# A bias row moved to TensorE, a later wait, and loads three turns ahead in the gather passes of a graph network

**Profile.** The page is one execution under the profiler, slowest core; times in us unless marked ns, Lnnn a source line. Parts: engine busy times, 40 slices in busy tenths (PEclk is TensorE's granted clock), DMA queues, the critical chain, the costliest instruction groups (busy, mean ns, idle before and its releaser), DMA issues. The chain is left out here.

```text
span 4721.7 us, 74901 instructions
## 1 busy us (share of the span) xinstructions
PE 3318.6 (70%) x20670; PEld 2606.0 (55%) x20670; DVE 3129.2 (66%) x13028; ACT 2444.0 (52%) x7163; POOL 3171.2 (67%) x3630
## 2 busy tenths in 40 slices
PE   1266985666999999999996665666877878831111
PEld 0023664555888888888885554663445657721111
DVE  2277997998888888888885775772223434544554
ACT  0002775776888888888885552114545643311111
POOL 6403767775888888888886664655656646656776
PEclk6598998999999999999998887888999989965555
DMA  0003653554222222222222443445657766732322
GB/s 21 4 1 99 186 174 134 194 194 165 71 77 75 75 78 77 78 77 77 75 77 66 129 133 101 135 128 164 226 187 240 267 212 205 219 118 82 94 90 75
DMA packets 311878, 575.84 MB, mean 122 GB/s; under 512 B 69502, under 2 KB 97975, under 8 KB 311466
## 3 DMA queue, kind: packets, MB, share of 16 engines
q1 hardware_dynamic: 235178, 443.56, 27.9%
q0 software_dynamic: 76288, 127.51, 10.0%
HBM read 301.23 MB, written 271.14 MB: 121 GB/s over the span
## 5 line engine op out<-in xcount | busy, mean ns | idle before, releaser
L561 POOL DMA_INDIRECT rows<-state,rows_of_src x588 | 556.9, 947 | 384.5 <-issue 154.8
L843 DVE TENSOR_TENSOR_SCAN x<-same,x,ps 128x512 f32<-128x512 uint8 x336 | 428.8, 1276 | 316.2 <-PE ps L1356 208.2
L1356 PE MATMUL ps<-ident,rows 128*128 128x128 f32 x1372 | 288.0, 317 | 448.1 <-ACT rows L1132 208.3
L1115 ACT ACTIVATE yTa<-ps 128x512 f32<-128x512 f32 x392 | 232.9, 594 | 590.2 <-PE ps L1338 338.0
L561 POOL DMA_INDIRECT rows<-lap,rows_of_lap x392 | 383.3, 978 | 218.4 <-issue 109.0
L1356 PEld LDWEIGHTS ps<-ident,rows 128*128 128x128 f32 x1372 | 202.5, 165 | 498.3 <-issue 336.1
L1120 ACT ACTIVATE sd<-mv,consts 128x4 f32<-128x4 f32 x588 | 174.7, 297 | 545.0 <-DVE mv L855 173.6
L644 POOL DMA_INDIRECT lk<-node_table,look_idx x392 | 386.3, 985 | 91.2 <-issue 74.7
L1494 PE MATMUL ps<-V,hT 128*128 128x128 f32 x3136 | 402.0, 281 | 5.7 <-ACT hT L1245 5.7
L1132 ACT ACTIVATE rows<-rows,lap_w 128x128 f32<-128x128 f32 (+1 forms) x784 | 269.6, 419 | 251.5 <-DMA rows<-lap,rows_of_lap 187.8
L959 DVE BATCH_NORM_STATS2 bn<-y 128x6 f32<-128x128 f32 x1764 | 378.3, 275 | 23.2 <-POOL y L596 23.1
(11 more groups left out here) (259 smaller groups left out, 9426.6 us busy)
## 6 DMA issues: line engine op xcount, KB each, us to landing
state_h<-hb SPq DMA_DIRECT2D x98, 512.0 KB
xin<-in_x_dram SPq DMA_DIRECT2D x196, 256.0 KB
out_dram<-outb SPq DMA_DIRECT2D x196, 256.0 KB
xe<-state SPq DMA_DIRECT2D x147, 256.0 KB
state<-outb SPq DMA_DIRECT2D x98, 256.0 KB
state<-oe SPq DMA_DIRECT2D x98, 256.0 KB
h_pre<-hb SPq DMA_DIRECT2D x49, 512.0 KB
rows<-in_edge_attr_10x_dram SPq DMA_DIRECT2D x48, 320.0 KB
```

Of the source, the lines that this page charges most:

```text
L561: gp.indirect_dma_start(out=dest[:, at, k, 0:width], out_offset=None, in_=table_, in_offset=bass.IndirectOffsetOnAxis(ap=index[:, c:c + 1] ...
L843: v.tensor_tensor_scan(t[0:np_, g.b].rearrange("p k d -> p (k d)"), same[0:np_, 512 * g.c:512 * g.c + 512], ps[0:np_, bk + g.b, :], t[0:np ...
L1356: i = t.transpose(bank(g.b)[:, k, :], rows[:, g.r, k, 0:P], ident[:, :])
```

**Timings so far.**

| | before |
|---|---|
| time, median of three (lowest, highest) | 4731.75 us (4730.0, 4743.02) |
| profiled execution: its time, its span | 4723.52 us, 4721.7 us |
| mean granted clock of TensorE, share of full | 0.867 |
| busy: TensorE, VectorE, GpSimd, ScalarE | 70%, 66%, 67%, 52% of the span |
| DMA | 575.84 MB, 122 GB/s mean |
| last waits, share of the span: TensorE, GpSimd, VectorE, ScalarE | 12%, 7%, 6%, 2% |

**Reference program.**

```python
# layer 2: mean-like neighbour sum, weighted by edges
neigh = segment_sum(x[src] * edge_weight[:, None], dst)
ws = segment_sum(edge_weight, dst)
rst = (x @ W_self.T + b_self + (neigh / max(ws, 1)[:, None]) @ W_neigh.T + b_neigh) / 2
x = layernorm(x + rst)
# layer 3
x = layernorm(x + relu(x @ w_s + segment_sum((x @ w_n)[src], dst)))
# layer 4: two Chebyshev convolutions with K = 3, 128 -> 256 -> 128
lap = lambda h: segment_sum(w[:, None] * h[src], dst)
cheb = lambda h, W, b: h @ W[0] + lap(h) @ W[1] + (2 * lap(lap(h)) - h) @ W[2] + b
x = layernorm(x + cheb(relu(cheb(x, W1, b1)), W2, b2))
```

**Change tried.** In L1 the bias row is now added on TensorE: a matmul with one row of ones and one row of the bias opens each accumulation of the own product. ScalarE copies that bank to SBUF (own_kept) at the head of its next turn, and VectorE reads the copy instead of adding the bias. In T1 the wait for the transposed rows (yTa) moves from ahead of both parts of the first product to ahead of the second part. In T2 the stored products are loaded three turns ahead into four buffers, where it was one turn ahead into two.

```diff
--- before.py
+++ after.py
@@ -180,7 +180,7 @@
         xe, oe = (sb(n, [P, RING, 4, P]) for n in ("xe", "oe"))
         agg_a, agg_b, gb_in = x3, x3b, y0
         hTs = (hT, u2)
-        pre_in = (y0, x3b)
+        pre_in = (y0, x3b, xin, outb)
 
         ps = ctx.enter_context(nc.psum_tensor("ps", [P, 8, 512], F32))
 
@@ -220,7 +220,7 @@
         out_scattered = transfer("out_scattered", RING, LU=4)
         x_in = transfer("x_in", nodes=1)
         xe_in = transfer("xe_in", RING, L1=1, L2=1, T1=1, LH=1, LU=1)
-        pre_arrived = transfer("pre_arrived", T2=1)
+        pre_arrived = transfer("pre_arrived", RING, T2=1)
         x3_in = transfer("x3_in", LU=1)
         rows_in = transfer("rows_in", RING, L1=4, L2=4, T1=4, T2=4, LH=4, LU=4)
         tail_in = sem("tail_in")
@@ -247,7 +247,7 @@
             signal(n, "tgt0") for n in ("same_made", "ew_put", "ws_turned", "ws_taken", "ws_max"))
         weighed = signal("weighed", "L1 T1 T2 LH LU")
         carried = signal("carried", {p: 2 if p in ("tgt0", "LH") else 1 for p in AGG})
-        step = signal("step", {"tgt0": 2, "L1": 2, "L2": 1, "LU": 3})
+        step = signal("step", {"tgt0": 2, "L1": 1, "L2": 1, "LU": 3})
         off_e = signal("off_e", "tgt0")
         bn_e, mv_e = signal("bn_e", "tgt0 L1 L2 LU"), signal("mv_e", "tgt0 L1 L2 LU")
         rs_e = signal("rs_e", "L1 L2 LU")
@@ -262,7 +262,7 @@
         softplus, ln_e = signal("softplus", {"tgt0": 4}), signal("ln_e", "tgt0")
         sd_e = signal("sd_e", "tgt0 L1 L2 LU")
         turned_kept = signal("turned_kept", "L1 L2 T1")
-        u_kept = signal("u_kept", "LH")
+        u_kept, own_kept = signal("u_kept", "LH"), signal("own_kept", "L1")
         lap_kept, pre_kept = signal("lap_kept", "T1"), signal("pre_kept", "T1")
         near_kept = signal("near_kept", "T2")
 
@@ -391,15 +391,15 @@
                     if not g.inside(QUADS):
                         return
                     if p == "T2":
-                        pre_added.wait(sp, p, g, back=2)
-                        sp.dma_start(flat(pre_in[g.b]), one(h_pre, g)).then_inc(pre_arrived.of(g), 16)
+                        pre_added.wait(sp, p, g, back=RING)
+                        sp.dma_start(flat(pre_in[g.r]), one(h_pre, g)).then_inc(pre_arrived.of(g), 16)
                     if p == "LU":
                         step.wait(sp, p, g, back=2, k=3)
                         sp.dma_start(gb_in[:, g.b], quad_of(state3, g)).then_inc(x3_in.of(g), 16)
 
                 def turn(g):
                     state_load(g.less(-3))
-                    more_load(g.less(-1))
+                    more_load(g.less(-3 if p == "T2" else -1))
                     g = g.less(LATE[p])
                     if not g.inside(QUADS):
                         return
@@ -424,7 +424,8 @@
                 enter(sp, p)
                 for c in range(3):
                     state_load(Turn(c))
-                more_load(Turn(0))
+                for c in range(3 if p == "T2" else 1):
+                    more_load(Turn(c))
                 run_turns(QUADS, LATE[p], turn)
                 if store is not None:
                     oe_st.wait_all(sp, p)
@@ -890,7 +891,7 @@
                         first_product.wait(dve, p, g)
                         pre_arrived.wait(dve, p, g)
                         h_turned.wait(dve, p, g, back=2)
-                        v.tensor_tensor(flat(hTs[g.b]), ps[:, 6:8, :].rearrange("p n c -> p (n c)"), flat(pre_in[g.b]), ALU.add)\
+                        v.tensor_tensor(flat(hTs[g.b]), ps[:, 6:8, :].rearrange("p n c -> p (n c)"), flat(pre_in[g.r]), ALU.add)\
                             .then_inc(pre_added.sem, 1)
                     if p == "tgt0" and g1.inside(QUADS):
                         ws_taken.wait(dve, p, g1)
@@ -914,15 +915,15 @@
                         moments(g)
                     elif p == "L1":
 
-                        own, near = SELF[g.b], NEIGH[g.b]
+                        near = NEIGH[g.b]
                         product.wait(dve, p, g)
-                        stepped(v.tensor_tensor(y3[:, 0], bank(own), all4(b1c[:, :]), ALU.add), g, 1)
+                        own_kept.wait(dve, p, g)
                         out_made.wait(dve, p, g, back=2)
                         for k in range(4):
                             c = 4 * g.c + k
-                            i = v.scalar_tensor_tensor(y1[:, g.b, k, :], bank(near)[:, k, :], winv[:, c:c + 1], y3[:, 0, k, :],
+                            i = v.scalar_tensor_tensor(y1[:, g.b, k, :], bank(near)[:, k, :], winv[:, c:c + 1], y3[:, g.b, k, :],
                                                        ALU.mult, ALU.add)
-                        stepped(i, g, 2)
+                        stepped(i, g, 1)
                         moments(g)
                     elif p == "L2":
 
@@ -1161,6 +1162,10 @@
 
                 def turn(g):
                     g1, g2, g3 = g.less(1), g.less(2), g.less(3)
+                    if p == "L1" and g1.inside(QUADS):
+                        product.wait(act, p, g1)
+                        step.wait(act, p, g1, back=2)
+                        a.activation(y3[:, g1.b], bank(SELF[g1.b]), ACT.Copy).then_inc(own_kept.sem, 1)
                     if p not in ("T1", "LU"):
                         weigh(g.less(-2))
                     if p == "tgt0":
@@ -1377,8 +1382,10 @@
                         own, near = SELF[g.b], NEIGH[g.b]
                         turned_kept.wait(pe, p, g)
                         step.wait(pe, p, g, back=2)
-                        for k in range(4):
-                            t.matmul(bank(own)[:, k, :], yTa[:, k, :], A1[:, :], start=True, stop=True)
+                        own_kept.wait(pe, p, g, back=2)
+                        for k in range(4):
+                            t.matmul(bank(own)[:, k, :], ones[0:1, :], b1c[0:1, :], start=True, stop=False)
+                            t.matmul(bank(own)[:, k, :], yTa[:, k, :], A1[:, :], start=False, stop=True)
                             i = t.matmul(bank(near)[:, k, :], q[k], wn_c[:, :], start=True, stop=True)
                         i.then_inc(product.sem, 1)
                     if p == "L2":
@@ -1392,9 +1399,10 @@
                         lap_kept.wait(pe, p, g, back=1)
                         turn4(p, g, lap_turned, agg_a[:, g.b], 2)
                         pre_kept.wait(pe, p, g, back=2)
-                        turned_kept.wait(pe, p, g)
                         for j in range(2):
                             for n, (w, r) in enumerate(((Gm1, agg_a[:, g.b]), (G02, yTa[:, :, :]))):
+                                if n == 1:
+                                    turned_kept.wait(pe, p, g)
                                 i = t.matmul(ps[:, HALVES[g.b][j], :], w[:, j * P:(j + 1) * P], r.rearrange("p k d -> p (k d)"),
                                              start=n == 0, stop=n == 1)
                         i.then_inc(first_product.sem, 1)
```

**Predicted.** No engine was taken as full in the three passes; each turn ends on a chain between engines. With no gain counted in L1, 4732 - 20 (T1) - 20 (T2) = 4692 us, range 4645 to 4745.

**Outcome.** The edit cost 3.5% of the run time.

| | before | after |
|---|---|---|
| time, median of 8 runs each (lowest, highest) | 4732.28 us (4723.74, 4743.66) | 4900.12 us (4896.93, 4906.41) |
| ratio, with its 95% interval | 1 | 1.0353 (1.034 to 1.0365) |
| span of the profiled execution | 4721.7 us | 4896.0 us |
| mean granted clock of TensorE | 0.867 | 0.834 |

What follows compares the result with a forecast made beforehand.

Steps and rivals of the forecast that it cites:

- L1's product: In L1, TensorE's product was to take about 2.7 us within a turn of about 5.5 us; no gain counted, plus or minus 25 us.
- the pace of the old ones: In L1, 8 more matmul instructions on TensorE were priced at 0.9 us at the quick pace, 1.7 at the slow.
- a loop over one turn: In L1, ScalarE waits for the product before weighing rows and copying transposes: about 5.5 us a turn against 5.9.
- the slow pace: In L1, product matmuls start 0.43 us apart in pairs, against 0.22 us when quick; part of the turns would fall to it.
- the idle time ahead of the product: In L1, TensorE's idling before the product: 4.33 us came before pairs 0.43 us apart, 0.73 us before pairs 0.22 us apart.
- the strongest way to slower: L1's 24 matmul instructions take 5.2 us instead of 2.7, turns 8 us, whole about 4795 us; slower given 0.17.
- T1 save 20 us: In T1, the first product no longer waits for the yTa copy, which held 33.1 us of idle time: 20 us saved.
- The turn of 5.57 us in the prediction: In T1, 49 turns were said to run from 3234 to 3507 us, 5.57 us each.
- T2 save 20 us: In T2, loading three turns ahead ends VectorE's 65.5 us load wait; turns of about 5.65 us become about 5.25: 20 us.

**Why the prediction was wrong.**

The main cause of the 3.5% is the one-row bias matmuls on TensorE in pass L1. Put alone onto TensorE, with VectorE and ScalarE working as before, they made the kernel 1.0324 times as long as before; with them left out, and all else changed, it took 0.9971 of the time before. They work in two ways. TensorE pauses around each change of height, from one row to 128 and back: a group of six matmul instructions, two of them low, takes 1.06 us at the full clock, and 0.67 us when all have 128 rows. And the granted clock falls, to 0.53 over the whole pass, at which the group takes 1.88 us. The fall of the clock is the larger part. A turn with low matmuls at the full clock, read in a run whose bias matmuls had 64 rows (they add the bias for half of the edges) and the same pauses, took 6.64 us (one product starts at 2781.84 us, the next at 2788.48); after the change a turn at the low clock took 9.97 us; before, a turn took 5.89 us on average of two. So of the 4.1 us that such a turn gained, about 3.3 us go with the clock, by this estimate. The two are not simply added: at the low clock the pauses are longer too (three pairs 0.43 us apart would make 1.29 us instead of 1.88). Both the changes of height and the few rows bring the clock down: it was 0.73 with the one-row matmuls of a turn put together, and 0.76 with 64 rows in place of one. What each takes was not parted.

- The prediction had L1's product stay near 2.7 us, and L1 neither gain nor lose more than 25 us. This is the step that failed. It priced the new matmuls at the pace of the old ones, 0.9 us for eight at the quick pace and 1.7 at the slow. That price held when they were given 128 rows: pairs 0.22 us apart, and L1 at 350.5 us beside 333.6 us with L1's old code. With one row the product took about 7.4 us, and L1 went from 321.0 to 500.0 us.
- It saw ScalarE's wait for the product, ahead of weighing rows and copying transposes, close a loop over one turn of about 5.5 us. The loop is there, but harmless by itself: with ScalarE's new copy and no bias matmul L1 took 328.0 us, 5.6 us less than with its old code. The turns of that run were mostly near 6.1 us.
- It let only a part of the turns fall to the slow pace, and read that pace from the idle time ahead of the product (4.33 us ahead of slow pairs, 0.73 us ahead of quick ones). After the change the idle time ahead of the product was again 0.73 us, TensorE was recorded busy for 434.35 of 500 us, and still the mean clock was 0.53. Idle time alone does not foretell the clock when some of the matmuls are low.
- It named the slow pace as the strongest way to slower, with turns of 8 us and 4795 us. The kind was right; the size fell short, since the pauses lengthen the product at the slow pace from the estimated 5.2 us to about 7.4 us.
- It had T1 save 20 us, out of 33.1 us of waits for the copy of yTa. T1 became 5.2 us shorter, little more than passes that were not touched. The first part of the product does start before the copy, but then the second part waits: idle time put down to the copy fell from 33.1 to 17.4 us only, and all idle time ahead of the product from 50.6 to 40.9 us. Quick and slow turns alternate in T1; the quick one went from 4.9 to 4.0 us and the slow one from 6.7 to 7.6 us. In the slow turns ScalarE, VectorE and GpSimd all go on together, 2 us after TensorE's recorded transposes; what holds them there was not found, and not tried. (The turn of 5.57 us in the prediction divides by 49 a stretch of 48 turns: it is 5.68 us.)
- It had T2 save 20 us, since the load would be there in time, and turns go from 5.65 to 5.25 us. The load is there: 65.5 us of VectorE's waits for it became none. But T2 became only 2.0 us shorter, and its turns went from 5.85 to 5.80 us, because other waits took the place of that for the load: the wait for TensorE's product rose from 59.5 to 108.7 us, and that for a releaser the profile does not show from 19.2 to 48.6 us. The step took the label of a wait for its worth. With L1's old code and T1 and T2 changed, the kernel took 0.9996 of the time before (0.9977 to 1.0014). What now sets T2's pace is not shown: these waits are labels too, and nothing was run to test them.

**What to carry to other kernels.**

A matmul that sums over one row was not cheap on TensorE here: its pair was recorded at 0.79 us, where pairs over 128 rows took 0.63 to 0.80 us beside it, it added pauses around each change of height, and it brought the clock down for all matmuls around it. Where a row must be added there, spread it over 128 partitions and multiply by the identity, or at least put the low matmuls together: here the first left +0.2% of the +3.5%, and the second +0.6% (in a run whose later matmuls overwrote the bias; with the bias kept it was not tried). Neither beat the addition left on VectorE, with which the kernel took 0.9996 of the time before. Before a wait is removed, look what else ends just after it: in T2 65.5 us of waits went, and the pass became 2.0 us shorter.

**What the runs showed of the hardware.**

TensorE pauses around a change between matmuls of different heights. At the full clock, from a 64-row or a one-row pair to a full one pass about 0.42 us, from that to the second full one 0.32 us, and back to the low one 0.32 us, against 0.22 us between pairs where all are full. At the low clock the three steps with one row are 0.72, 0.59 and 0.57 us, against 0.43 us. The weight load shows where: at a change of height it starts only with its matmul (after the change both at 2784.17 us), and between two full pairs 0.21 us ahead of it (2784.55 and 2784.76 us). The Trainium skill's page "TensorEngine Tiling (Array Packing)", section "Key Properties", says that a change of tiling mode drains TensorE; these rows agree, if a matmul of 64 rows or fewer counts as another mode.

The granted clock of L1 was 0.80 with no bias matmul, 0.86 with full-height ones, 0.76 with 64 rows, 0.73 with one row grouped, and 0.53 with one row between the others. The Trainium skill's page "TensorE: Matmul & The Clock Gate", section "What's actually happening", has the low rate as the default state, from which activity releases the array. The rows agree that the clock is a matter of what the array does, and show a case in which an engine recorded busy for 87% of a stretch (434.35 of 500 us) stays near the low level.
